# A post-norm decoder layer on eight cores: where the context's loads are issued, how the positions arrive, who squares, and a new order of work

**Profile.** One profiled execution on the slowest core, in us unless ns is written; L12 is line 12 of the kernel. 1 busy time (PEld: TensorE's weight loads), 2 busy tenths in 40 slices (PEclk: granted clock), 3 DMA queues, 4 the chain that ended last, 5 costly groups with the idle time before them and its releaser, 6 DMA issues.

```text
span 79.5 us, 1607 instructions; the slowest of 8 cores (75.1 to 79.5 us)
## 1 busy us (share of the span) xinstructions
PE 68.2 (86%) x607; PEld 42.7 (54%) x607; DVE 50.2 (63%) x144; ACT 30.6 (38%) x68; POOL 6.5 (8%) x19
## 2 busy tenths in 40 slices
PE   2996998079999999999999999998999999989000
PEld 1332451076318598733799752826986797677000
DVE  2000091799009899889699526999992587954820
ACT  0420012399657677729616000685980300001000
POOL 2002000000520300000200000003002020200020
PEclk9999999985899999999999999999999999999997
DMA  0789999987910000000000000000000000000001
GB/s 0 147 250 296 133 103 214 317 246 206 380 51 23 27 10 4 0 0 8 0 0 0 0 0 0 8 0 0 0 0 0 0 8 0 4 8 0 0 8 66
DMA packets 3205, 5.01 MB, mean 63 GB/s; under 512 B 632, under 2 KB 1788, under 8 KB 3196
## 3 DMA queue, kind: packets, MB, share of 16 engines
q1 hardware_dynamic: 1996, 3.24, 14.7%
q10 hardware_dynamic: 1200, 1.64, 9.0%
HBM read 4.75 MB, written 0.13 MB: 61 GB/s over the span
## 4 chain that ended last, share of the span: by engine, by line
PE 57%; DMA 16%; issue 10%; DVE 6%; ACTq 3%; ACT 2%; POOL 1%; POOLq 1%; DVEq 0%
DMA w_v<-in_wv 16%; PE ps L824 15%; PE ps L893 6%; PE ps L903 6%; PE ps L833 5%; PE ps L919 5%; DVE xnmax L720 3%; ACTq L415 3%; PE ps L951 3%; PE ps L926 3%; PE ps L909 3%; PE ps L1054 2%; PE ps L1014 2%; ACT probs L475 2%; PE ps L961 1%
## 5 line engine op out<-in xcount | busy, mean ns | idle before, releaser
L455 ACT ACTIVATE probs<-probs,nmax 128x512 f32<-128x512 f32 x16 | 11.4, 712 | 6.5 <-DVE nmax L578 6.4
L578 DVE CUSTOM_DVE_ANT_0 probs<-ps,pos,consts_sb 128x512 f32<-128x512 f32 x16 | 11.2, 747 | 2.6 <-DMA pos<-in_posrow 2.1
L824 PE MATMUL ps<-wide_sb,probs 128*128 128x128 f32 x96 | 12.4, 277 | 0.3 <-ACT probs L475 0.3
L824 PEld LDWEIGHTS ps<-wide_sb,probs 128*128 128x128 f32 x96 | 10.5, 141 | 3.5 <-issue 2.8
L475 ACT ACTIVATE probs<-ps,xnmax 128x1024 f32<-128x1024 f32 x4 | 4.5, 1114 | 7.3 <-DVE xnmax L720 7.3
L893 PE MATMUL ps<-w_v,xT_sb 128*128 128x256 f32 x16 | 4.7, 450 | 2.7 <-DMA w_v<-in_wv 2.7
L841 PE MATMUL ps<-warm 128*128 128x512 bf16 x11 | 4.9, 632 | 1.5 <-DVE warm L529 1.5
L536 DVE TENSOR_SCALAR kT<-ps,consts_sb 128x512 f32<-128x512 f32 x1 | 0.8, 751 | 8.5 <-PE ps L856 8.5
L893 PEld LDWEIGHTS ps<-w_v,xT_sb 128*128 128x128 f32 x16 | 3.3, 218 | 3.9 <-DVE nmax L578 3.5
L625 DVE COPY pt<-ps 128x512 f32<-128x512 f32 x8 | 5.2, 683 | 0.3
L720 DVE TENSOR_REDUCE xnmax<-ps 128x1 f32<-128x1024 f32 x4 | 4.8, 1216 | 0.6 <-PE ps L1054 0.6
(11 more groups left out here) (158 smaller groups left out, 102.5 us busy)
## 6 DMA issues: line engine op xcount, KB each, us to landing
w_ffn<-in_wffn SPq DMA_DIRECT2D x1, 768.0 KB, 6.0
ctx_hi<-in_ctxhi SPq DMA_DIRECT2D x1, 512.0 KB, 11.4
w_k<-in_wk ACTq DMA_DIRECT2D x2, 128.0 KB, 5.3
xT_sb<-in_xT SPq DMA_DIRECT2D x1, 256.0 KB, 6.0
w_q<-in_wq ACTq DMA_DIRECT2D x1, 256.0 KB, 6.8
ctx_lo<-in_ctxlo SPq DMA_DIRECT2D x1, 256.0 KB, 13.0
w_v<-in_wv ACTq DMA_DIRECT2D x1, 256.0 KB, 13.0
w_kvhi<-in_wkvhi ACTq DMA_DIRECT2D x1, 256.0 KB, 12.4
```

What stands on the lines that cost most here:

```text
L455: act.activation(probs[:, u, c, r, :], probs[:, u, c, r, :], ACT.Exp, bias=nmax[:, n:n + 1], scale=-1.0, accum_out=sums[:, n:n + 1]).then_ ...
L578: dve.tensor_tensor_reduce(out=probs[:, u, c, r, :], in0=bank(("A", u, c), r), in1=pos[:, :], scale=const["nslope"][:, 4 * c + r:4 * c + r ...
L824: ins = pe.transpose(b_[:, i * rows:i * rows + rows], src[:, i * P:i * P + P], ident[0:rows, 0:rows])
```

**Old kernel.**

| what | before |
|---|---|
| device time, median of 3 (lowest to highest) | 80.69 us (80.36 to 82.37) |
| the profiled execution: its own time, its span | 81.29 us, 79.5 us (core 5) |
| spans of cores 0 to 7 in it | 75.1, 76.9, 78.1, 77.9, 76.0, 79.5, 78.4, 75.4 us |
| busy on core 5: PE, VectorE, ScalarE, GpSimd | 68.2, 50.2, 30.6, 6.5 us |
| moved by DMA | 5.01 MB |
| PE, 40 slices of the span | 2996998079999999999999999998999999989000 |
| VectorE, 40 slices | 2000091799009899889699526999992587954820 |
| ScalarE, 40 slices | 0420012399657677729616000685980300001000 |
| granted TensorE clock, 40 slices | 9999999985899999999999999999999999999997 |
| DMA engines' busy share, 40 slices | 0789999987910000000000000000000000000001 |
| landing after issue: w_q; w_v; positions; context's upper part | 6.8; 13.0; 11.6; 11.4 us |
| one warm-up product, 128 x 512 in bf16 (11 of them take 4.9 us) | 0.63 us with its pipeline, 0.44 us apart |

**Task.**

```python
x = _layernorm(x + attn(x))        # 16 heads of 16, ALiBi bias slope_h * (key - query), softmax over 512 keys
x = _layernorm(x + xattn(x, ctx))  # 1024 context rows of 192; a masked query's scores are all -1e9
x = _layernorm(x + ffn(x))
# ffn: xr = mu_r * x + (1 - mu_r) * x_prev;  xk = mu_k * x + (1 - mu_k) * x_prev
#      out = sigmoid(xr @ W_r.T) * (square(relu(xk @ W_k.T)) @ W_v.T)
```

**Modification.** Each chunk of x now comes whole over SyncE's queue, and w_v comes over SyncE's queue right behind the constants. SyncE then waits until w_q has landed before it issues the context's loads and all that stands behind them. The positions come as two short rows in bf16 (multiples of four, and the rest), and one product with a row of ones spreads them over 128 partitions into PSUM, from where VectorE copies them to a bf16 tile. In the last stage VectorE and ScalarE take one half each of relu and square, and the `fr` product and its tanh are cut into two halves. The order of all four engines is new: `E` and both `v` stand ahead of the first transposes and of `xk 0`, and copies out of PSUM are shared out anew (VectorE 6 `pev`, 1 `xpev`, 2 `xkev`, 1 `xvev` where it had 8, 3, 3, 3; the scaling `sclXE` goes from GpSimd to VectorE).

```diff
 
 ORDER = {
     "pe": """
-    k 0 @01; q @23; k 1; A 0 0 @0456; A 0 1 @1237; v 1 @4; xk 0 @26; E @7; tr 0 0 3 @3; v 0 @5; tr 0 0 0 @1; A 1 0
-    @0267; trE @3; tr 0 1 3 @1; tr 0 0 2 @4; tr 0 0 1 @5; tr 0 1 1 @2; tr 0 1 0 @3; tr 0 1 2 @0; C 0 0 @4; R 0 @5; C 0
-    1; A 1 1 @0123; wo T @6; xk 1 @17; tr 1 1 1 @6; tr 1 0 2 @0; tr 1 1 3 @5; tr 1 0 1 @4; R 1 @6; x1T m @1; tr 1 1 2
-    @5; tr 1 0 0 @2; tr 1 1 0 @3; tr 1 0 3 @5; xq m @1; xv 1 @07; X 0 m @2356; XE m @4; C 1 0 @7; C 1 1; X 1 m @0156;
-    xtr 0 0 1 m @4; wo B @7; xtr 0 1 1 m @4; xtrE m @2; xtr 0 1 0 m @3; xtr 0 0 0 m @0; xtr 1 0 1 m @1; xtr 1 0 0 m
-    @6; xtr 1 1 0 m @4; CX 0 1 m @23; xv 0 @05; xtr 1 1 1 m @1; mean @7; CX 0 0 m; xR m @6; CX 1 1 m; CX 1 0 m; xadd
-    @45; xT 0 m; xT 1 m; x2T B @0; fill 0 4 @1; selB A @7; x2T T @6; sel A; fk A @23; fr A @6; fv 0 A @4; fv 1 A @5
+    k 0 @01; q @23; k 1; pos @0; A 0 0 @2456; A 0 1 @0137; E @5; v 1 @6; v 0 @3; tr 0 0 2 @2; tr 0 1 2 @1; tr 0 1 3
+    @0; xk 0 @57; tr 0 1 0 @6; A 1 1 @0134; tr 0 0 0 @2; tr 0 0 1 @5; tr 0 1 1 @7; R 0 @6; tr 0 0 3 @2; trE @0; A 1 0
+    @1457; C 0 0 @6; C 0 1; tr 1 1 1 @0; tr 1 1 0 @7; tr 1 0 3 @2; wo T @3; tr 1 1 2 @2; xk 1 @45; x1T m @6; tr 1 0 2
+    @7; tr 1 0 1 @0; xq m @1; R 1 @0; tr 1 0 0 @3; X 0 m @4567; tr 1 1 3 @2; C 1 0 @3; C 1 1; XE m @2; wo B @3; xtr 0
+    1 1 m @1; X 1 m @4567; xtr 0 0 1 m @0; xtr 0 1 0 m @1; xv 1 @23; xtr 1 1 1 m @0; xtrE m @1; xtr 1 1 0 m @4; xtr 1
+    0 1 m @5; xtr 0 0 0 m @6; xR m @7; xtr 1 0 0 m @2; CX 0 1 m @01; xv 0 @34; mean @5; CX 1 1 m; CX 1 0 m; CX 0 0 m;
+    xadd @67; xT 1 m; xT 0 m; x2T B @2; fill 0 4 @3; selB A @4; x2T T @5; sel A; fk A @01; fr 1 A @5; fr 0 A @6; fv 0
+    A @7; fv 1 A @5
 """,
     "act": """
-    kev 1; exp 0 0 1; exp 0 0 3; csum 0; exp 0 1 1; exp 0 1 0; csum 1; exp 0 0 0; exp 0 0 2; xkev 0 0; exp 0 1 3;
-    expE; pev 0 0 3; exp 0 1 2; pev 0 0 0; exp 1 0 1; pev 0 0 2; exp 1 0 0; pev 0 1 0; pev 0 1 1; exp 1 0 2; exp 1 0
-    3; exp 1 1 1; exp 1 1 2; exp 1 1 3; exp 1 1 0; pev 1 1 1; x1ev m; pev 1 1 2; pev 1 1 0; xexp 0 1 m; xexpE m; xexp
-    0 0 m; xpev 0 0 1 m; xexp 1 0 m; xexp 1 1 m; xpev 0 1 0 m; xpev 1 0 1 m; xpev 1 0 0 m; xpev 1 1 0 m; xvev 0 1;
-    tanh A
+    kev 1; exp 0 0 2; exp 0 0 3; exp 0 1 2; csum 0; exp 0 1 3; exp 0 1 1; exp 0 1 0; exp 0 0 0; expE; pev 0 1 3; csum
+    1; pev 0 1 2; exp 0 0 1; xkev 0 0; pev 0 1 0; pev 0 0 0; pev 0 0 1; pev 0 1 1; exp 1 1 3; exp 1 1 1; exp 1 1 0;
+    exp 1 1 2; exp 1 0 3; exp 1 0 1; exp 1 0 2; pev 1 0 3; pev 1 1 0; exp 1 0 0; xkev 1 1; x1ev m; pev 1 0 1; pev 1 1
+    3; xexp 0 1 m; xexp 0 0 m; xexpE m; xpev 0 1 1 m; xpev 0 0 1 m; xpev 0 1 0 m; xexp 1 0 m; xexp 1 1 m; xvev 1 0;
+    xvev 1 1; xpev 1 1 1 m; xpev 1 0 1 m; xpev 0 0 0 m; xpev 1 0 0 m; xvev 0 0; sq 1 A; tanh 1 A; tanh 0 A
 """,
     "dve": """
-    kev 0; qev 0 1; qev 0 0; qev 1 0; qev 1 1; qE 0; qE 1; amin 0 0 1; amin 0 0 3; amin 0 1 3; amin 0 1 1; amin 0 1 0;
-    amin 0 1 2; amin 0 0 0; amin 0 0 2; count; aminE; dmT; xkev 0 1; vev 1; rcpE; vev 0; tab 0; amin 1 0 1; evE; amin
-    1 0 0; pev 0 0 1; pev 0 1 3; pev 0 1 2; amin 1 0 2; amin 1 0 3; Rev 0; mul 0; amin 1 1 1; amin 1 1 2; amin 1 1 3;
-    l1a T; amin 1 1 0; l1b T; tab 1; xkev 1 0; l1n T; pev 1 1 3; xkev 1 1; Rev 1; pev 1 0 2; pev 1 0 0; pev 1 0 3; pev
-    1 0 1; xqev m; qxE m; xvev 1 1; xvev 1 0; xmax 0 1 m; xmaxE m; xmax 0 0 m; mul 1; rcpXE m; xmax 1 0 m; xmax 1 1 m;
-    xpev 0 1 1 m; xevE m; xpev 0 0 0 m; l1a B; xtab m; l1b B; l1n B; xvev 0 0; xpev 1 1 1 m; l2a B; l2b B; xRev m;
-    mulX 0 m; mulX 1 m; l2n B; l2s T 0; l2s T 1; l2b T; sc T; x2ev B; scl T; mixr B; mixk B; x2ev T; mixk T 0; mixk T
-    1; mixr T; sq A; gate 0 A; gate 1 A; l3b A; l3n A
+    kev 0; qev 0 1; qev 0 0; qev 1 0; qE 0; qev 1 1; posev; qE 1; amin 0 0 2; amin 0 0 3; amin 0 1 2; amin 0 1 1; amin
+    0 1 3; amin 0 1 0; vev 1; amin 0 0 0; dmT; aminE; vev 0; count; amin 0 0 1; rcpE; pev 0 0 2; xkev 0 1; tab 0; amin
+    1 1 0; amin 1 1 3; amin 1 1 1; Rev 0; pev 0 0 3; evE; amin 1 1 2; amin 1 0 3; amin 1 0 1; amin 1 0 2; mul 0; pev 1
+    1 1; amin 1 0 0; l1a T; pev 1 1 2; l1b T; tab 1; l1n T; xkev 1 0; pev 1 0 2; xqev m; qxE m; Rev 1; pev 1 0 0; xmax
+    0 1 m; xmax 0 0 m; mul 1; xmaxE m; l1a B; l1b B; rcpXE m; sclXE m; xmax 1 0 m; l1n B; xmax 1 1 m; xtab m; xevE m;
+    xpev 1 1 0 m; xRev m; xvev 0 1; l2a B; l2b B; mulX 1 m; mulX 0 m; l2n B; l2s T 1; l2s T 0; l2b T; sc T; x2ev B;
+    scl T; mixk B; mixr B; x2ev T; mixk T 0; mixk T 1; mixr T; sq 0 A; gate 0 A; gate 1 A; l3b A; l3n A
 """,
     "pool": """
-    xb T; xb B; sclE; l1p T; sclXE m; l1p B; l2p B; l2p T; l3p A
+    xb T; xb B; sclE; l1p T; l1p B; l2p B; l2p T; l3p A
...
         return ("gate", 1, a[0])
     if kind == "mean":
         return ("l2a", "B")
+    if kind == "fk":
+        return ("sq", n, a[0])
     if kind == "fill":
         return None
-    after = {"v": "vev", "E": "aminE", "tr": "pev", "trE": "evE", "wo": "l1a", "x1T": "x1ev",
-             "XE": "xexpE", "xtr": "xpev", "xtrE": "xevE", "R": "Rev", "xR": "xRev", "x2T": "mixr", "fk": "sq", "fr": "tanh",
+    after = {"pos": "posev", "v": "vev", "E": "aminE", "tr": "pev", "trE": "evE", "wo": "l1a", "x1T": "x1ev",
+             "XE": "xexpE", "xtr": "xpev", "xtrE": "xevE", "R": "Rev", "xR": "xRev", "x2T": "mixr", "fr": "tanh",
              "fv": "gate"}[kind]
     return (after, *a)
...
@@ -230,7 +231,7 @@
 
         shift = {t: sb(f"shift{t}", [ROWS[t], 2 * NF[t] + ALL]) for t in "TB"}
         scaled = sb("scaled", [NT, 2 * TAIL + ALL])
-        pos = sb("pos", [P, S], F16)
+        pos_row, ones_row, pos = sb("pos_row", [2, S], BF16), sb("ones_row", [2, P], BF16), sb("pos", [P, S])
...
@@ -346,10 +347,12 @@
             def load(dst, src, s):
                 sp.dma_start(dst, src).then_inc(s, 16)
 
-            load(xT_sb[0:96, 0, :], xT[0:96, 0:S], in_x0)
+            load(xT_sb[:, 0, :], xT[:, 0:S], in_x0)
             load(xT_sb[:, 1, :], xT[:, S:2 * S], in_x1)
             load(consts_sb[:, :], consts, in_const)
+            load(w_v[:, :, :].rearrange("p c n -> p (c n)"), wv, in_wv)
             load(wide_sb[:, :], wide, in_wide)
+            sp.wait_ge(in_wq, 16)
             load(ctx_hi[:, :], ctxhi, in_ctxhi)
             load(ctx_lo[:, :], ctxlo, in_ctxlo)
...
@@ -415,20 +418,21 @@
                 act.dma_start(dst, src).then_inc(s, 16)
 
             load(w_k[:, 0, :], wk[:, 0:D], in_wk0)
-            load(xT_sb[96:P, 0, :], xT[96:P, 0:S], in_x0)
             load(w_k[:, 1, :], wk[:, D:2 * D], in_wk1)
+            load(pos_row[:, :], posrow, in_pos)
             load(w_q[:, :, :].rearrange("p c n -> p (c n)"), wq, in_wq)
-            load(pos[:, :], posrow.rearrange("(a n) -> a n", a=1).broadcast_to([P, S]), in_pos)
             act.wait_ge(warm_ready, 2)
             act.activation(pre[:, :], warm[:, 0:1], ACT.Exp)
-            load(w_v[:, :, :].rearrange("p c n -> p (c n)"), wv, in_wv)
             load(bv_r[:, :], bv.rearrange("(a n) -> a n", a=1).broadcast_to([P, D]), in_bv)
             load(w_kvhi[:, :], wkvhi, in_wkvhi)
             load(w_kvlo[:, :], wkvlo, in_wkvlo)
 
             def act_do(e):
                 kind, a = e[0], e[1:]
-                if kind == "kev":
+                if kind == "posev":
+                    act.wait_ge(*done("pos"))
+                    act.activation(pos[:, :], bank(("pos",)), ACT.Copy).then_inc(*up(e))
...
@@ -488,10 +492,16 @@
                     t = a[0]
                     act.wait_ge(*done("x2T", t))
                     act.activation(ahead[:, :, AT[home(t)]], mixing(t)[:, :, 1, :], ACT.Copy).then_inc(*up(e))
+                elif kind == "sq":
+                    c, t = a
+                    act.wait_ge(*done("fk", t))
+                    act.activation(kact[:, c, :], bank(("fk", t), c)[:, 0:ALL], ACT.Relu).then_inc(relu_ready, 1)
+                    act.wait_ge(relu_ready, 1 if t == "A" else 2)
+                    act.activation(ksq[:, c, :], kact[:, c, :], ACT.Square).then_inc(*up(e))
                 elif kind == "tanh":
-                    t = a[0]
-                    act.wait_ge(*done("fr", t))
-                    act.activation(tanh[:, :], bank(("fr", t))[:, 0:D], ACT.Tanh, scale=0.5).then_inc(*up(e))
+                    h, t = a
+                    act.wait_ge(*done("fr", h, t))
+                    act.activation(tanh[:, h * P:h * P + P], bank(("fr", h, t))[:, 0:P], ACT.Tanh, scale=0.5).then_inc(*up(e))
...
             def dve_do(e):
                 kind, a = e[0], e[1:]
-                if kind == "kev":
+                if kind == "posev":
+                    dve.wait_ge(*done("pos"))
+                    dve.tensor_copy(pos[:, :], bank(("pos",))).then_inc(*up(e))
+                elif kind == "kev":
                     dve.wait_ge(*done("k", a[0]))
                     dve.wait_ge(in_const, 16)
                     dve.tensor_scalar(kT[:, a[0], :], bank(("k", 0), a[0]), const["bk"][:, a[0]:a[0] + 1], None, ALU.add)\
@@ -574,13 +589,13 @@
```

(54 more changed lines are left out.)

**Predicted.** PE's chain of waits from 16.30 us to the last stage was taken as the bound, so time removed before it shortens the end: 4.0 us gained less 0.7 us for new short waits, predicting 77.4 us, range 75.8 to 79.3.

**Effect.** The kernel now needs 3.7% less time.

The changed kernel takes 77.66 us (median of 4 runs, 77.3 to 78.02) where the kernel before takes 80.61 us beside it: ratio 0.963, 95% interval 0.957 to 0.969. The profiled execution took 77.77 us with a span of 75.6 us, again on core 5. Every core became shorter, and they came together: the spans of cores 0 to 7 are 73.5, 74.6, 75.0, 74.3, 74.8, 75.6, 75.2 and 74.6 us.

What follows compares the result with a forecast made beforehand.

Steps and rivals of the forecast that it cites:

- The sum on that core: On core 5: 2.7 us idle, 1.1 and 0.6 us of slow products, less 0.4 us for the position product: 4.0 us gained.
- products at a low clock: First eight value products (2.85 against 1.73 us) and context's keys (2.52 against 1.95 us): 1.1 and 0.6 us to gain.
- new short waits: 0.7 us taken off the gain, as the context is issued near 9 us and the order is tight.
- the wait for w_v: After its scores PE stands still 2.7 us until w_v lands; with w_v ahead of the context, this wait was expected gone.
- The new order: PE's work after the start stays the same; new lists take seven copies of about 0.67 us off VectorE and add two.
- The way to the other side: SyncE's held loads land after PE wants them, or new banks make PE wait on VectorE: 3 us, 80.4 us; slower: 0.03.
- The last stage: The square ended when the `fr` product did, so halving it brings nothing on the path.
- VectorE's head start: VectorE starts 1.3 us earlier rather than 4, but with copies taken off it should follow PE.

**Why the prediction was right.**

**The main cause of the 3 us.** In the kernel before, loads came later than PE wanted them: behind the q product w_v, the positions, and the context's weights, and on one core w_q itself. After the change PE meets them landed. From the q product to the core's end the eight cores took 65.8 to 69.8 us before and 65.2 to 65.5 us after, and the core that waited for nothing before (65.8 us) shows how little the rest of the change is worth. The slowest core sets the time, so it moved by the waits: its span fell from 79.5 to 75.6 us. The size is less sure than the direction: when both kernels were run again, the gain over 10 and 12 executions was 1.8 us (79.41 for 81.25 us).

**The sum on that core held.** Forecast were 2.7 us of idle time, 1.1 and 0.6 us of products at a low clock, less 0.4 us for the product that spreads the positions: 4.0 us. Measured from q to end: 4.5 us less. The wait of 2.7 us is gone, the value products take 0.9 us less (4.58 to 3.65 us), the first context keys 0.8 us less (2.52 to 1.72 us) and the second 0.2 us (1.95 to 1.72 us), the position product costs 0.32 us. Against that q itself started 0.6 us later on this core (10.29 for 9.71 us), by w_q's landing. The forecast also took 0.7 us off for new short waits behind q; none came in that execution, and that the late q cost nearly the same is luck. The median moved by 2.95 us where 3.3 us were forecast.

**The clock.** Before, PE stood from 13.64 to 16.30 us and the granted clock was 0.76 from 17 to 24 us; after, it is 1.00 there. Where a core waited 2.9 us in the kernel with w_v early and nothing else changed, the clock was 0.51 from 17 to 24 us, which is the 1.2 GHz level for nearly all of that stretch, and four context products took 3.75 us against 1.88 us at 2.4 GHz. The Trainium skill (TensorE: Matmul & The Clock Gate, Part 1: The HAM clock gate) says that an idle PE array falls from 2.4 to 1.2 GHz by a gate that passes 4 of 8 pulses; this doubling agrees.

**The step that missed: the gain was priced by the wait for w_v, and the positions only by what their product costs.** The forecast put w_v and the short position rows ahead of the context and expected neither wait; with both in place that came. But the early w_v does nothing alone: with the loads' edits (x whole and w_v early over SyncE's queue, SyncE waiting for w_q) and nothing else the kernel took 81.03 us beside 80.84 us, and PE waited up to 3.4 us for the context instead. With w_v moved and SyncE not waiting, three of four executions took 82.65 to 83.07 us and one 77.86 us. With the loads' edits and the positions product in the old order, it took 78.47 us (77.68 to 80.68, three executions), and PE waited at most 0.6 us behind q on any core of the profiled one. So the positions product, entered as a cost of 0.4 us, is what makes the early w_v pay. The new order was entered at nothing. From q to end it takes 65.2 to 65.5 us where the old one takes 66.0 to 66.7 us with the same loads; with loads' edits and broadcast positions it took 78.40 us (four executions), and with the positions product but the old loads 79.75 us (three). The ranges of these kernels overlap with one another and with that of the changed kernel run again (77.52 to 82.63 us), so they are not ranked.

**Where the loads' time goes.** From 3 to 19 us the DMA engines are busy 0.76 to 1.01 of the time and move 186 to 289 GB/s, the mean of eight cores in stretches of 2 us, before as after. Moving one load ahead pushes another back: the context landed at 10.9 to 14.0 us before, and at 14.0 to 18.6 us with the loads' edits alone. Before its first context product the old order wants x, w_k, w_q, w_v, the constants, the positions, the bias rows, the context's upper part and its weights, and the table `wide_sb` is loaded ahead of the context too: 2.5 MB, wanted at about 15.3 us when nothing else waits. At about 230 GB/s from 3 us on (an estimate from these stretches) that much is in at 14 us, not counting the lower parts that share the flow; so one core is in time and the next is not. The new order puts `E`, the second value product and three transposes ahead, so that PE wants the context at 18.6 to 20.7 us, 6.3 us after it landed on the slowest core. ScalarE gained far less room: in the new order it sums over the context at 14.6 to 16.7 us, 0.1 to 2.7 us after the landing. With the new order and broadcast positions it is this step that waited, 3.3 us on one core and 2.8 us on another, and it held back the exponentials that PE's transposes need.

**The broadcast costs more than its bytes.** The positions product takes 0.13 MB off the flow (4.88 for 5.01 MB in all), some 0.6 us at 230 GB/s (an estimate). Yet in three pairs of kernels that differ in the positions alone, w_v landed 1.6 to 2.2 us earlier without the broadcast, in the mean of eight cores: at 8.6 for 10.8 us (new loads, old order), 9.0 and in a second profile 9.4 for 11.0 us (new loads and order) and 12.4 for 14.6 us (old loads, new order). With w_v early and the positions broadcast, 7 of 24 cores had moved only 1.6 to 1.8 MB by 13 us, and the context landed there at 16.7 to 18.6 us; with the positions product no core of 40 had it later than 15.6 us. These are one profiled execution of each kernel. Why the broadcast holds the other loads up by so much was not isolated.

One queue's loads hold up the other's. With SyncE's wait removed and nothing else changed, SyncE issued the context at 3.1 us and not at 8 to 10 us, and the context's weights, which come over ScalarE's queue, landed at 13.8 us in the mean of eight cores and not at 11.6 us. The Trainium skill (DMA: Bandwidth & Descriptors, section Issuing engines are not separate DMA queues) says that transfers issued from different engines run on the same 16 DMA engines and interleave there. These landings agree with it.

**The way to the other side was named rightly.** The forecast had held loads landing after PE wants them, 3 us, as its strongest counter. That is what the loads' edits do in the old order with the positions broadcast, at 3.4 us. It did not say that the positions product is what keeps this away.

**The last stage.** The forecast gave the shared squares nothing. From the first `fk` product to the issue of the store core 5 took 6.34 us before (70.44 to 76.78 us) and 6.08 us after (67.26 to 73.34 us): 0.26 us gained, as the last products start 1.86 us and not 2.10 us behind `fk`.

**VectorE's head start** was forecast at 1.3 us and was 0.6 us (13.76 for 14.32 us), as the later q delayed it; with 47.4 us of busy time for 50.2 us it held nothing up in that execution.

**SyncE's wait** for w_q shows no gain of its own: without it the kernel has the same ratio to the kernel before, 0.966, and w_q is as early. It brings the context's weights 2 us forward, which the new order does not need.

**What to carry to other kernels.**

When loads fill the first part of a kernel, a wait for one load is a wait for the sum of all that stands ahead of it: write down what each step of every engine needs in all, and when, and check that against the rate, before moving one load forward (here ScalarE wanted the context 4 us before PE did). Put work that needs little ahead of work that needs much, and take bytes out of the flow (a row spread on the chip in place of a broadcast load, which here gave back more than its bytes). Judge by the spans of all cores and by the stretch behind the first common product, not by the core that was slowest once; and keep small loads that another engine waits for ahead of a wait that holds a queue back.

**What the runs showed that was not expected.**

- The same kernel has, from one execution to the next, different cores that wait for loads: over 77 us were 0.38 and 0.50 of the core spans of the kernel before and 0.11 of those of the changed kernel when it was run again, though every core does the same work. A profile of one execution shows one draw of this.
- A wait of 2 to 3 us can cost more than itself: behind waits of 2.7, 3.4 and 2.9 us the clock from 17 to 24 us was 0.76, 0.76 and 0.51. Waits for w_q ahead of the q product did the same: behind 2.3 us on core 2 of the kernel before the clock from 11 to 14 us was 0.59, and that core took 67.6 us from q to end with no wait in it over 0.3 us. In the kernel with the early w_v alone, the core that waited 2.9 us took 5.9 us more from q to end than the fastest (71.7 and 65.8 us). It does not always: with all of the loads' edits alone, a core that waited 3.0 us kept 1.00 there and took 4.0 us more (69.6 and 65.6 us), and with the new order and positions product but the old loads, waits of 1.5 to 1.8 us for w_q left the clock at 1.00 on four cores, where one of 1.9 us was followed by 0.64 from 11 to 14 us on another.
- A load's size said little about its landing: in one execution of the changed kernel the mask loads, 227 bytes in all, were issued from 11.2 to 12.6 us and released VectorE at 21.9 us on the core that waited for them, while the 256 KB of w_o issued behind them took 9.6 us.
